# The recurrence block of a four-part network: transposes placed among the MLP's matmuls, the residual by accumulating transposes, squares summed by GpSimd

### What is the reference?

```python
def _L0_attn_a_ref(hidden_states, ...):          # hidden_states = _layernorm(x)
    residual = hidden_states
    h = _rms_norm(hidden_states, norm_w)
    gate = jax.nn.gelu(h @ fc_gate_w.T + fc_gate_b, approximate=False)
    hs = h @ fc_w.T + fc_b
    r = jax.nn.sigmoid(h @ fc_r_w.T + fc_r_b)
    i = jax.nn.sigmoid(h @ fc_i_w.T + fc_i_b)
    a = jnp.exp(-8.0 * jax.nn.softplus(alpha) * r)
    s = jnp.sqrt(1.0 - a * a) * hs * i
    # scan over positions: o = a_t * carry + s_t
    hs2 = out * gate + residual
    h2 = _rms_norm(hs2, norm2_w)
    g2 = jax.nn.gelu(h2 @ mlp_gate_w.T + mlp_gate_b, approximate=False)
    f2 = h2 @ mlp_fc_w.T + mlp_fc_b
    return f2 * g2 @ out_w.T + out_b + hs2
x = x + _L0_attn_a_ref(_layernorm(x, axis=-1), ...)
```

### What does the change do?

The transposes of a chunk, so far one stage ahead of the MLP's matmuls, become four groups of four that are issued after the MLP's ring steps 9, 11, 13 and 15, where the pass has both stages; VectorE's copies of them follow its products of the same steps. The matmuls that add `hs2` to the output carry `is_transpose=True`. GpSimd adds the two halves of the squares, and the mean of squares is one matmul over the sum instead of two.

```diff
--- before.py
+++ after.py
@@ -120,6 +120,7 @@
         gate = sb("gate", [P, KD, CH])
         hs2 = sb("hs2", [P, 2, KD, CH])
         sq = sb("sq", [P, KD, CH])
+        sq_sum = sb("sq_sum", [P, CH])
         rms = sb("rms", [P, CH])
         inv_rms = sb("inv_rms", [P, CH])
         h2 = sb("h2", [P, KD, CH])
@@ -146,12 +147,14 @@
         decay_ready, na2_ready, beta_ready = sem("decay_ready"), sem("na2_ready"), sem("beta_ready")
         drive_steps = sem("drive_steps")
         hs2_steps, hs2_ready, sq_ready = sem("hs2_steps"), sem("hs2_ready"), sem("sq_ready")
+        sq_halves = sem("sq_halves")
         norm_steps, stats_steps, dve_passed = sem("norm_steps"), sem("stats_steps"), sem("dve_passed")
         ms_done, rms_ready, inv_ready, h2_ready = sem("ms_done"), sem("rms_ready"), sem("inv_ready"), sem("h2_ready")
         mlp_done, mg_read, mf_read = sem("mlp_done"), sem("mg_read"), sem("mf_read")
         out_done, out_read = sem("out_done"), sem("out_read")
         y_stored = [sem("y_stored0"), sem("y_stored1")]
         NW = 4
+        TURNS = (9, 11, 13, 15)
 
         def pipeline(eng, stages):
 
@@ -225,7 +228,10 @@
                                       outb[:, :].unsqueeze(1).broadcast_to([P, TB, D]), ALU.add).then_inc(xb_ready, 1)
                 if has(k, "P"):
                     eng.wait_ge(hs2_ready, at.n + 1)
-                    eng.tensor_tensor(sq[:, :, :], hs2[:, at.parity], hs2[:, at.parity], ALU.mult).then_inc(sq_ready, 1)
+                    eng.tensor_tensor(sq[:, :, :], hs2[:, at.parity], hs2[:, at.parity], ALU.mult).then_inc(sq_halves, 1)
+                    eng.wait_ge(sq_halves, at.n + 1)
+                    at.wait(eng, ms_done, at.n)
+                    eng.tensor_tensor(sq_sum[:, :], sq[:, 0], sq[:, 1], ALU.add).then_inc(sq_ready, 1)
 
             pipeline(eng, stages)
 
@@ -318,24 +324,28 @@
                                        skip_group_check=True)
                         for kb in range(KD):
                             mm = eng.matmul(dst[:, kb * P:kb * P + P], hs2[:, c.parity, kb, t * P:t * P + P],
-                                            ident[:, :], start=False, stop=True, skip_group_check=True)
+                                            ident[:, :], start=False, stop=True, is_transpose=True, skip_group_check=True)
                         mm.then_inc(out_done, 1)
-                if has(k, "T"):
+                def turn(q):
                     c = at.shift(1)
-                    eng.wait_ge(rows_ready, c.n + 1)
+                    src = (u_rows, h_rows)[q // 2]
+                    if q == 0:
+                        eng.wait_ge(rows_ready, c.n + 1)
+                    if q < 2:
+                        c.wait(eng, tr_read, 4 * c.n)
+                        if q == 1:
+                            last = at.shift(-1)
+                            last.wait(eng, rms_ready, last.n + 1)
+                    else:
+                        eng.wait_ge(tr_read, 4 * c.n + q - 1)
+                    for t in range(TB):
+                        mm = eng.transpose(ps_tr[:, q % 2, t * P:t * P + P], src[:, t, (q % 2) * P:(q % 2) * P + P],
+                                           ident[:, :])
+                    mm.then_inc(tr_done, 1)
+
+                if has(k, "T") and not has(k, "M"):
                     for q in range(4):
-                        src = (u_rows, h_rows)[q // 2]
-                        if q < 2:
-                            c.wait(eng, tr_read, 4 * c.n)
-                            if q == 1:
-                                last = at.shift(-1)
-                                last.wait(eng, rms_ready, last.n + 1)
-                        else:
-                            eng.wait_ge(tr_read, 4 * c.n + q - 1)
-                        for t in range(TB):
-                            mm = eng.transpose(ps_tr[:, q % 2, t * P:t * P + P], src[:, t, (q % 2) * P:(q % 2) * P + P],
-                                               ident[:, :])
-                        mm.then_inc(tr_done, 1)
+                        turn(q)
                 if has(k, "M"):
                     c = at.shift(-1)
                     eng.wait_ge(h2_ready, c.n + 1)
@@ -360,13 +370,13 @@
                             mm = eng.matmul(ring[:, s % RING], w_mlp[:, kb, s % 2, j * P:j * P + P], h2[:, kb],
                                             start=kb == 0, stop=kb == KD - 1)
                         mm.then_inc(mlp_done, 1)
+                        if has(k, "T") and s in TURNS:
+                            turn(TURNS.index(s))
                 if has(k, "P"):
                     eng.wait_ge(sq_ready, at.n + 1)
                     if has(k, "T"):
                         eng.wait_ge(tr_read, 4 * at.n + 8)
-                    for kb in range(KD):
-                        mm = eng.matmul(ps_tr[:, 1], mean_w[:, :], sq[:, kb], start=kb == 0, stop=kb == KD - 1)
-                    mm.then_inc(ms_done, 1)
+                    eng.matmul(ps_tr[:, 1], mean_w[:, :], sq_sum[:, :], start=True, stop=True).then_inc(ms_done, 1)
 
             pipeline(eng, stages)
 
@@ -430,11 +440,10 @@
                                             ALU.subtract, ALU.mult)
                 ins.then_inc(rows_ready, 1)
 
-            def turn_stage(c):
-                for q in range(4):
-                    eng.wait_ge(tr_done, 4 * c.n + q + 1)
-                    dst = u_cols[:, c.parity, q] if q < 2 else h_cols[:, q - 2]
-                    eng.tensor_copy(dst, ps_tr[:, q % 2]).then_inc(tr_read, 1)
+            def turned(c, q):
+                eng.wait_ge(tr_done, 4 * c.n + q + 1)
+                dst = u_cols[:, c.parity, q] if q < 2 else h_cols[:, q - 2]
+                eng.tensor_copy(dst, ps_tr[:, q % 2]).then_inc(tr_read, 1)
 
             def out_read_stage(c, t):
                 eng.wait_ge(out_done, TB * c.n + t + 1)
@@ -486,8 +495,9 @@
                                                ALU.mult, ALU.add).then_inc(drive_steps, 1)
                 if has(k, "O"):
                     out_read_stage(at.shift(-2), 3)
-                if has(k, "T"):
-                    turn_stage(at.shift(1))
+                if has(k, "T") and not has(k, "M"):
+                    for q in range(4):
+                        turned(at.shift(1), q)
                 if has(k, "P"):
                     eng.wait_ge(g_read, KD * at.n + KD)
                     eng.wait_ge(drive_steps, 3 * at.n + 3)
@@ -502,6 +512,8 @@
                         bias = table[:, col["mf"] + j:col["mf"] + j + 1]
                         eng.scalar_tensor_tensor(v[:, j], ring[:, (9 + 2 * j) % RING], bias, g2[:, j % 2],
                                                  ALU.add, ALU.mult).then_inc(mf_read, 1)
+                        if has(k, "T") and 2 * j + 9 in TURNS:
+                            turned(at.shift(1), TURNS.index(2 * j + 9))
                 setup_stage(k)
 
             pipeline(eng, stages)
```

### Where does the old version spend its time?

One profiled execution on the slowest core, in us unless ns is written; L12 is line 12 of the kernel. 1 busy time (PEld: TensorE's weight loads), 2 busy tenths in 40 slices (PEclk: granted clock), 3 DMA queues, 4 the chain that ended last, 5 costly groups with the idle time before them and its releaser, 6 DMA issues. The chain is left out here.

```text
span 4340.9 us, 47932 instructions
## 1 busy us (share of the span) xinstructions
PE 3687.4 (85%) x16250; PEld 2426.6 (56%) x16250; DVE 2674.0 (62%) x4154; ACT 1905.0 (44%) x2906; POOL 2173.2 (50%) x1142
## 2 busy tenths in 40 slices
PE   6999999975499996788888888888888867189999
PEld 3555555564466663455555555555555557176666
DVE  5444444447711113798899899998899996851111
ACT  3323333311121222777777777777777752022211
POOL 0000000000233331899999999999999980033332
PEclk8999999975599998888999899998899975569999
DMA  1000000033034443000000000000000005114443
GB/s 62 30 29 29 29 29 24 20 93 119 10 88 110 121 116 110 10 6 15 15 15 15 15 15 15 15 15 15 15 15 10 10 10 162 39 24 121 121 122 66
DMA packets 195571, 206.55 MB, mean 48 GB/s; under 512 B 37824, under 2 KB 182080, under 8 KB 195408
## 3 DMA queue, kind: packets, MB, share of 16 engines
q1 hardware_dynamic: 170832, 169.87, 12.7%
q0 software_dynamic: 24576, 34.62, 4.4%
HBM read 153.01 MB, written 51.45 MB: 47 GB/s over the span
## 5 line engine op out<-in xcount | busy, mean ns | idle before, releaser
L1415 POOL TENSOR_TENSOR b_hc<-b_du,b_b_all 128x1024 f32<-128x1024 f32 x512 | 1198.7, 2369 | 117.1 <-PE b_ps_y L1728 103.3
L1560 ACT ACTIVATE b_ps_a<-b_delta,b_a_log 128x512 f32<-128x512 f32 x1024 | 688.0, 690 | 255.5 <-DVE b_hc L1834 250.9
L1728 PEld LDWEIGHTS b_ps_y<-b_ident,b_hc 128*128 128x128 f32 x4096 | 546.6, 157 | 198.1 <-issue 88.1
L1834 DVE TENSOR_TENSOR_SCAN b_hc<-b_ps_a,b_carry,b_hc 128x512 f32<-128x512 f32 x512 | 624.5, 1266 | 44.5 <-ACT b_ps_a L1560 25.2
L1728 PE MATMUL b_ps_y<-b_ident,b_hc 128*128 128x128 f32 x4096 | 616.5, 301 | 32.8 <-POOL b_hc L1425 32.8
L1834 DVE TENSOR_TENSOR_SCAN b_hc<-b_ps_a,b_hc 128x512 f32<-128x512 f32 x512 | 607.8, 1215 | 50.6 <-ACT b_ps_a L1560 29.6
L1849 DVE TENSOR_TENSOR b_hc<-b_hc,b_ps_c 128x1024 f32<-128x1024 f32 x352 | 422.4, 1200 | 53.3 <-PE b_ps_c L1735 52.4
L228 POOL TENSOR_TENSOR a_sq<-a_hs 128x1024 f32<-128x1024 f32 x16 | 30.9, 1932 | 795.1 <-DVE a_hs L496 795.1
L1425 POOL TENSOR_TENSOR b_hc<-b_hc,b_c_some 128x1024 f32<-128x1024 f32 x160 | 379.0, 2369 | 7.2 <-DVE b_carry L1840 3.7
L360 PE MATMUL a_ring<-a_h,a_w_mlp 128*128 128x512 f32 x768 | 349.6, 617 | 0.0
L281 ACT ACTIVATE a_g<-a_ring,a_table 128x512 f32<-128x512 f32 x96 | 66.0, 687 | 467.6 <-PE a_ring L360 467.6
(11 more groups left out here) (386 smaller groups left out, 6004.7 us busy)
## 6 DMA issues: line engine op xcount, KB each, us to landing
f_w<-in_f_w SPq DMA_DIRECT2D x32, 1024.0 KB, 7.8
g_w<-in_f_w SPq DMA_DIRECT2D x32, 1024.0 KB, 7.7
b_xr<-x SPq DMA_DIRECT2D x17, 512.0 KB, 4.4
a_xt<-in_x SPq DMA_DIRECT2D x16, 512.0 KB, 4.0
a_xr<-in_x SPq DMA_DIRECT2D x16, 512.0 KB, 4.7
x<-a_yt SPq DMA_DIRECT2D x16, 512.0 KB, 3.2
f_xt<-x SPq DMA_DIRECT2D x16, 512.0 KB, 4.4
rows_tab<-f_xn SPq DMA_DIRECT2D x16, 512.0 KB, 3.2
```

What stands on the lines that cost most here:

```text
L1415: eng.tensor_tensor(hc[:, u % RING], du[:, Hu % 2, 2 * i:2 * i + 2], b_all[:, n].unsqueeze(1).broadcast_to([P, 2, CH]), ALU.mult).then_inc ...
L1560: eng.activation(ps_a[:, q % BANKS], delta[:, H % 2, 2 * i + j], ACT.Exp, scale=a_log[:, 2 * i + j, n:n + 1]).then_inc(a_ready, 1)
L1728: mm = eng.matmul(ps_y[:, t, j * P:j * P + P], hc[:, m % RING, j, t * P:t * P + P], ident[:, :], start=False, stop=m % NS == NS - 1, is_tr ...
L1834: eng.tensor_tensor_scan(h, ps_a[:, (2 * m + j) % BANKS], h, first, ALU.mult, ALU.add).then_inc(scanned, 1)
```

### How fast was the old version?

| | us |
|---|---|
| median of 3 executions | 4341.23 |
| profiled execution, its time | 4342.63 |
| its span | 4340.9 |
| span, TensorE matmuls busy | 3687.4 (85%) |
| 400 to 800 us, TensorE matmuls busy | 376.22 of 400 |
| 400 to 800 us, VectorE busy | 197.74 of 400 |
| 400 to 800 us, ScalarE busy | 119.88 of 400 |
| 400 to 800 us, GpSimd busy | 29.43 of 400 |
| granted TensorE clock, 400 to 800 us | 0.96 of full speed |

### What happened to the run time?

Faster: a run takes 2.2% less time than it did.

The changed kernel takes 4245.69 us (median of four runs, 4243.13 to 4248.18), the kernel before 4341.18 us beside it: 95.5 us less, a ratio of 0.9779 with a 95% interval of 0.9765 to 0.9794. The forecast was 4254 us with a range from 4242 to 4274. The profiled execution took 4243.13 us, its span is 4241.4 us.

The account below looks back on a forecast made before the run. The prediction took TensorE's issue and idle time to bound the recurrence block. Terms of 60, 18 and 14 us summed to 92, of which 87 were kept, giving 4254 us with a range from 4242 to 4274.

Parts of the forecast that it names:

- TensorE's stream sets the pace of the block: Recurrence block of 16 chunks: TensorE was busy 376 of 400 us, so what it issues and where it idles decides.
- The transposes and the slow start of the MLP: In 14 chunks with both stages: moved transposes and an MLP without slow loads save 4.3 us each, 60 us.
- The slow start: MLP's 48 loads after the transposes' wait: 20.6 us at the later pace instead of 20.9 in the chunk shown.
- the moved transposes: Between the MLP's matmuls, 16 transposes cost only their issue: 1.8 us, rounded up to 2.1 for shape changes.
- The residual: Output stage: two transposes replace four passes per quarter, 1.3 us a chunk; 1.1 counted for possible waits, times 16: 18 us.
- The mean of squares: Mean stage: two passes instead of four in 1.71 us, saving 0.86 us, times 16: 14 us.
- The risk that VectorE's copies would hold up its products: MLP waits for a ring bank: 7 us lost in each of 14 chunks, ending near 4350 us; slower given 0.02.
- The 5 us taken off for uneven chunks: Whole block: the 92 us sum was lowered to 87 for uneven chunks at the edges and in the loop.
- a first term: Transposes moved into the MLP, with its slow start gone: 60 us in 14 chunks.
- a second: Residual as transposes in the output stage: 18 us over 16 chunks.

### Why was the prediction right, and which term was too small?

The main cause of the 95.5 us is the place of the transposes. With only the transposes moved into the MLP the kernel took 4259.48 us, 82.4 us less than before. They had two costs where they stood. One is the wait for VectorE's copies out of the two transpose banks, which left TensorE idle for some 3.4 us in each chunk. The other is the clock: with that idle time TensorE's granted clock fell to 0.50 (1.2 GHz), and the second half of the transposes and the start of the MLP ran at half pace. With the wait kept but filled with matmuls that nobody reads, the kernel took 4318.12 us, 23.7 us less than before, its clock at 1.00 from 100 to 700 us. So about 24 of the 82 us are the clock, and the other 59 mostly the wait itself: of the 5.51 us by which a steady chunk got shorter with the transposes moved, 1.77 are the clock and 3.74 nearly all the wait. In the first pass of the pipeline, which the filled wait left alone, the moved transposes won another 7.8 us.

Point by point:

- That TensorE's stream sets the pace of the block, so that what leaves it counts in full: right. The period of a chunk fell from 55.46 to 48.28 us, and TensorE is busy for 300 of 300 us in both windows after.
- The transposes and the slow start of the MLP were forecast at 60 us in 14 chunks, 4.3 us in each. The traces have 5.5 us: 5.95 us of transposes and 21.6 us of MLP before, 22.04 us of both after, 72 us in 13 steady chunks and 79 with the first pass. This is the term that was too small. Two steps of it were off. The slow start was priced from the one chunk that was read, where the MLP took 20.9 us, and as 0.3 us over a full pace of 20.6. That chunk was the second mildest of all: the 14 chunks range from 20.89 to 22.56 us. And the full pace is 20.28 us, that of an MLP without a wait ahead, and not 20.6. So the slow start cost 1.34 us in the mean, 19 us in 14 chunks where 5 was counted. And the moved transposes were put at 2.1 us a chunk; they cost 1.76, 5 us less.
- The residual was forecast at 18 us. It is worth 11 us in the whole change: without it the changed kernel saved 84.4 instead of 95.5 us. In a quarter the four passes took 0.55 us and the two transposing ones 0.32, not the 0.23 of a long run of transposes, and 0.17 us of waiting for VectorE's read came up in the last quarter of some chunks. Alone, without the moved transposes, it was worth 10.1 us, with 0.39 us less in a period, because TensorE then only waited longer for VectorE.
- The mean of squares was forecast at 14 us and measured at 14.7 alone; its own stage gives 13.8 of that.
- The risk that VectorE's copies would hold up its products, and with them the ring of the MLP: it didn't come. VectorE still waited 2.3 to 2.5 us for TensorE ahead of its later products.
- The 5 us taken off for uneven chunks had no row behind it. Terms of 60, 18 and 14 gave 92 us, and 87 was forecast; the runs have 79 to 82, 10 to 11 and 15. That the forecast of 4254 us came within 8.3 us of the 4245.69 measured is in part luck: a first term some 20 us too small was offset by a second 7 us too large, and the sum of the three parts lies above what the runs of the whole change gave. In the profiles the three parts alone shorten the block by 79.4, 9.4 and 13.3 us, together 102.1, and the whole change by 100.7. The runs gave 95.5. The likely reason is that the rest of the kernel, which isn't changed, differs by several microseconds from run to run (3409.0 to 3415.7 us in seven profiles); the runs without a profile can't be taken apart, so this isn't shown.

The Trainium skill, page "TensorE: Matmul & The Clock Gate", section "HAM oscillation — how this bites in real kernels", describes a matmul kernel in which TensorE's wait for each DMA transfer makes the next piece of work start at the slow clock. This case's traces agree, with a wait for VectorE in place of a transfer: 0.50 in the 5 us after a wait of 3.67 us, and 1.00 with the wait filled. They differ in that one wait of 3.51 us, in the kernel with the squares' change alone, was followed by 1.00.

### What carries over to other kernels?

A short idle time of TensorE inside a busy loop can cost more than its length, here 1.8 us on top of some 3.4. Look at the granted clock and the spacing of weight loads just behind it, in several iterations, since the price differed fourfold between chunks here. Work that needs a round trip to another engine, as transposes with two banks do, can be cut into pieces and put between matmuls that are ready, with the copies behind that engine's own work of the same steps; here that took the wait away whole. A saving ahead of a wait for another engine can be eaten by that wait and count once the wait is gone: of the 0.92 us a chunk that left the residual's own passes, 0.39 came through with the wait in place and 0.82 without it. So remove the wait first.

### What did the runs show of the hardware that wasn't expected?

- The same wait was followed by very different losses: in neighbouring chunks the MLP took 20.92 and 22.44 us, after waits of 3.61 and 3.67 us. The granted clock, read in steps of one microsecond, says what the difference is. For the first it was down from 414 us and up again within 417 to 418, so that 1.3 us of the MLP ran slow; for the second it was down from 469 and up within 475 to 476, so 4.3 us of the MLP ran slow. Half of 1.3 and 4.3 us is 0.6 and 2.2 us, and these are the two losses over 20.28 us. The losses come in a pattern of four chunks: 22.56, 21.79, 21.19 and 20.92 us, then 22.44, 21.68, 21.13 and 20.89. Why the slow stretch starts and ends where it does isn't settled by these runs.
- A float32 transpose of 128x128 is issued every 0.114 us in a run of eight, but two among matmuls took 0.32 us, and a group of four between the MLP's matmuls 0.44 us (1.76 us for four groups). A plain float32 matmul of the same shape takes two instructions and 0.275 us. So a pair pays about 0.1 us for standing among other shapes, and a group of four nothing that shows here. The Trainium skill, page "TensorE: Matmul & The Clock Gate", section "Terms", calls the transpose mode four times faster for FP32. The measured gain here is smaller and decides: the residual went from 0.55 to 0.32 us, 1.7 times, and in a run of eight it is 0.275 against 0.114 us, 2.4 times.
- With 16 transposes in each chunk spread among float32 matmuls the clock stayed at 1.00 from 100 to 700 us.
